# One instruction for the two sequences of a pair in the last stage of a two-layer block

## What was changed

In stage C, instructions that take no scalar of their own per token are issued once over both sequences of a pair, over adjacent tiles or PSUM banks, and signal once. The softmax scaling, four instructions with a scalar per row, becomes one multiply with the inverse sums broadcast. Instructions with a per-token scalar (exponentials, norms, roundings, squares with their sums, outputs) stay apart. DVE takes the variance base ahead of the maximum in the list. TensorE's products stay as they are; its waits go by pairs.

```diff
+        def both(first, n=BANK):
+            return psum[:, first * BANK:(first + PAIR) * BANK].rearrange("p (s d) -> p s d", s=PAIR)[:, :, 0:n]
...
             def c_residual(g):
-                for s, n in pair_seqs(g):
-                    pool.wait_ge(ffn1_scaled, n + 1)
-                    nc.gpsimd.tensor_tensor(seq(x_all, n), ffn1[s], seq(x_all, n), ALU.add).then_inc(x3_ready, 1)
+                pool.wait_ge(ffn1_scaled, g + 1)
+                nc.gpsimd.tensor_tensor(pair_of(x_all, g), ffn1_pair, pair_of(x_all, g), ALU.add).then_inc(x3_ready, 1)
...
             def c_prob(g):
-                for s, n in pair_seqs(g):
-                    act.wait_ge(pT_ready, n + 1)
-                    nc.scalar.activation(probT[s], attn_bank(s), ACT.Copy).then_inc(probT_ready, 1)
+                act.wait_ge(pT_ready, (g + 1) * PAIR)
+                nc.scalar.activation(probT_pair, bank(PAIR, PAIR * BANK), ACT.Copy).then_inc(probT_ready, 1)
...
             def c_relu(g):
-                for s, n in pair_seqs(g):
-                    act.wait_ge(up2_ready, n + 1)
-                    act.wait_ge(fly1_ready, n + 1)
-                    nc.scalar.activation(sq[s], up_bank(s), ACT.Relu).then_inc(relu_ready, 1)
+                act.wait_ge(up2_ready, (g + 1) * PAIR)
+                act.wait_ge(fly1_ready, g + 1)
+                nc.scalar.activation(sq_pair, bank(2 * PAIR, PAIR * BANK), ACT.Relu).then_inc(relu_ready, 1)
...
             def c_max(g):
-                for s, n in pair_seqs(g):
-                    dve.wait_ge(score_ready, n + 1)
-                    nc.vector.tensor_reduce(neg_max[s], attn_bank(s).rearrange("p (c k) -> p c k", c=KC), AX.X, ALU.max,
-                                            negate=True).then_inc(max_ready, 1)
+                dve.wait_ge(score_ready, (g + 1) * PAIR)
+                nc.vector.tensor_reduce(neg_max[:, :], bank(PAIR, PAIR * BANK).rearrange("p (r k) -> p r k", k=DIM), AX.X, ALU.max,
+                                        negate=True).then_inc(max_ready, 1)
...
             def c_softmax(g):
-                for s, n in pair_seqs(g):
-                    dve.wait_ge(inv_ready, n + 1)
-                    for c in range(KC):
-                        last = nc.vector.tensor_scalar(prob[s][:, c * DIM:(c + 1) * DIM], attn_bank(s, DIM, c * DIM),
-                                                       row_inv[:, s * KC + c:s * KC + c + 1], None, ALU.mult)
-                    last.then_inc(prob_ready, 1)
+                dve.wait_ge(inv_ready, g + 1)
+                nc.vector.tensor_tensor(prob_pair.rearrange("p (r k) -> p r k", k=DIM), bank(PAIR, PAIR * BANK).rearrange("p (r k) -> p r k", k=DIM),
+                                        row_inv[:, :].unsqueeze(2).to_broadcast([P, PAIR * KC, DIM]), ALU.mult).then_inc(prob_ready, 1)
...
             def c_square(g):
-                for s, n in pair_seqs(g):
-                    dve.wait_ge(relu_ready, n + 1)
-                    nc.vector.tensor_tensor(sq[s], up_bank(s), sq[s], ALU.mult).then_inc(sq_ready, 1)
+                dve.wait_ge(relu_ready, g + 1)
+                nc.vector.tensor_tensor(sq_pair, bank(2 * PAIR, PAIR * BANK), sq_pair, ALU.mult).then_inc(sq_ready, 1)
 
             def c_max_rq(g):
-                for s, n in pair_seqs(g):
-                    dve.wait_ge(had2_ready, n + 1)
-                    nc.vector.tensor_reduce(a2[:, ds(n, 1)], down_bank(s), AX.X, ALU.max, apply_absolute_value=True).then_inc(a2_ready, 1)
+                dve.wait_ge(had2_ready, (g + 1) * PAIR)
+                nc.vector.tensor_reduce(pair_cols(a2, g), both(3 * PAIR), AX.X, ALU.max, apply_absolute_value=True).then_inc(a2_ready, 1)
...
-                    (1, c_row_inv), (1, c_softmax), (2, c_max_xq), (2, c_x4_base), (4, c_out), (2, c_limit_xq), (2, c_unit_xq),
+                    (1, c_row_inv), (1, c_softmax), (2, c_x4_base), (2, c_max_xq), (4, c_out), (2, c_limit_xq), (2, c_unit_xq),
```

More of the change, by code:

```diff
@@ L150, in build @@
         num_t, den_t = (split(states[:, i * cells:(i + 1) * cells], KC * SPAN) for i in range(2))
-        log_den, recip, mix, x2 = ring("log_den", DIM), ring("recip", DIM), ring("mix", DIM), ring("x2", DIM)
+        log_den_all, recip_all, x2_all = (sb(name, [P, STREAMS * DIM]) for name in ("log_den", "recip", "x2"))
+        log_den, recip, x2 = (split(t, DIM) for t in (log_den_all, recip_all, x2_all))
+        mix = ring("mix", DIM)
         newton = log_den
@@ L160, in pair @@
             return [t[:, s * cols:(s + 1) * cols] for s in range(PAIR)]
-        qh = [t.bitcast(BF16) for t in pair(entries[:, :], HID1 // 2)]
+        qh_pair = entries[:, 0:HID1].bitcast(BF16).rearrange("p (c t) -> p c t", c=OC1)
         ffn1, xn, qT, v_t = x2[:PAIR], kn[:PAIR], log_den[:PAIR], ctx_t[:PAIR]
         x3_stats, x3_mv, x3_veps, x3_rstd = x_stats[:PAIR], x_mv[:, :PAIR, :], x_veps[:, :PAIR], x_rstd[:, :PAIR]
-        neg_max = pair(sb("neg_max", [P, PAIR * KC])[:, :], KC)
+        neg_max = sb("neg_max", [P, PAIR * KC])
         row_sum, row_inv = sb("row_sum", [P, PAIR * KC]), sb("row_inv", [P, PAIR * KC])
@@ L168, in build, with by_seq @@
         fold, x4T = kn[PAIR:], log_den[PAIR:]
-        xq, xqT = x2[PAIR:], [t[:, 0:P].bitcast(BF16) for t in ctx_t[PAIR:]]
+        xq = x2[PAIR:]
         sq, fly1, fly2, rq = (pair(z_all[:, i * PAIR * HID2:(i + 1) * PAIR * HID2], HID2) for i in range(4))
         rqT = [t.bitcast(BF16) for t in recip[:PAIR]]
+        prob_pair, probT_pair = entries[:, HID1:HID1 + PAIR * 2 * DIM], states[:, 0:PAIR * 2 * DIM]
+        ffn1_pair, qT_pair, x4T_pair = x2_all[:, 0:PAIR * DIM], log_den_all[:, 0:PAIR * DIM], log_den_all[:, PAIR * DIM:2 * PAIR * DIM]
+        fold_pair = kn_all[:, PAIR * DIM:2 * PAIR * DIM]
+        xq_flat = ctx_all[:, PAIR * DIM:PAIR * DIM + DIM].bitcast(BF16)
+        xqT = pair(xq_flat, DIM)
+        rqT_pair = recip_all[:, 0:PAIR * DIM].bitcast(BF16)
+        sq_pair, fly1_pair, fly2_pair = (z_all[:, i * PAIR * HID2:(i + 1) * PAIR * HID2] for i in range(3))
+        def by_seq(t):
+            return t.rearrange("p (s d) -> p s d", s=PAIR)
         ssq, g1_base, g1, a1, lim1, q1, f1, d1, g2, i2, a2, lim2, q2, f2, d2 = (
@@ L256, in down_bank, with pair_of @@
             return bank(3 * PAIR + s, n, at)
+        def both(first, n=BANK):
+            return psum[:, first * BANK:(first + PAIR) * BANK].rearrange("p (s d) -> p s d", s=PAIR)[:, :, 0:n]
+        def pair_of(t, g):
+            return t[:, ds(g * PAIR * DIM, PAIR * DIM)]
         def stage_c(engine, *work):
@@ L376, in c_fold @@
             def c_fold(g):
-                for s, n in pair_seqs(g):
[L379 to L382, removed]
+                pool.wait_ge(x4_ready, g + 2)
+                lo, hi = (by_seq(pair_of(x_all, g))[:, :, i * P:(i + 1) * P] for i in range(2))
+                nc.gpsimd.tensor_tensor(by_seq(fold_pair)[:, :, 0:P], lo, hi, ALU.add)
+                nc.gpsimd.tensor_tensor(by_seq(fold_pair)[:, :, P:DIM], lo, hi, ALU.subtract).then_inc(fold_ready, 1)
             def c_x4_rstd(g):
@@ L388, in c_fly1 @@
             def c_fly1(g):
-                for s, n in pair_seqs(g):
[L391 to L394, removed]
-            def c_fly2(g):
-                for s, n in pair_seqs(g):
[L398 to L403, removed]
+                pool.wait_ge(sq_ready, g + 2)
+                a, b = (t.rearrange("p (h l t) -> p h l t", h=2 * PAIR, l=2) for t in (sq_pair, fly1_pair))
+                nc.gpsimd.tensor_tensor(b[:, :, 0, :], a[:, :, 0, :], a[:, :, 1, :], ALU.add)
+                nc.gpsimd.tensor_tensor(b[:, :, 1, :], a[:, :, 0, :], a[:, :, 1, :], ALU.subtract).then_inc(fly1_ready, 1)
+            def c_fly2(g):
+                pool.wait_ge(fly1_ready, g + 2)
+                b, c = (t.rearrange("p (s h t) -> p s h t", s=PAIR, h=2) for t in (fly1_pair, fly2_pair))
+                nc.gpsimd.tensor_tensor(c[:, :, 0, :], b[:, :, 0, :], b[:, :, 1, :], ALU.add)
+                nc.gpsimd.tensor_tensor(c[:, :, 1, :], b[:, :, 0, :], b[:, :, 1, :], ALU.subtract).then_inc(fly2_ready, 1)
+            pool.sem_inc(fly1_ready, 1)
             stage_c(pool, (3, c_fly2), (0, c_residual), (2, c_x4_rstd), (0, c_x3_rstd), (1, c_fold), (2, c_fly1))
@@ L504, in c_hidden @@
             def c_hidden(g):
-                for s, n in pair_seqs(g):
-                    h = hid_v[:, :, ds(n * TOK, TOK)]
-                    nc.scalar.activation(h, h, ACT.Identity, bias=round_bias[:, :], scale=scale_col[:, 3:4]).then_inc(h_rounded, 1)
-            def c_query(g):
-                for s, n in pair_seqs(g):
-                    act.wait_ge(q_ready, n + 1)
-                    nc.scalar.activation(qT[s], bank(s, DIM), ACT.Identity, bias=qkv_bias[:, 0:1]).then_inc(qT_ready, 1)
@@ L514, in c_exp, with c_query @@
-            def c_exp(g):
-                for s, n in pair_seqs(g):
-                    act.wait_ge(max_ready, n + 1)
+                h = hid_v[:, :, ds(g * PAIR * TOK, PAIR * TOK)]
```

(111 more changed lines are left out.)

## The computation

```python
def reference(x, ctx, ...):
    x = x + wkv(w, u, layernorm(x), ctx)              # scan over the 128 tokens
    x = x + dyn_quant_ffn(layernorm(x), w1, b1, w2, b2)   # per-tensor int8 scales, gelu, 1024 wide
    q, k, v = QW @ layernorm(x) + Qb, KW @ ctx + Kb, VW @ ctx + Vb   # over tokens, per sequence
    x = x + swapaxes(softmax(q @ k.T) @ v)            # scores 256 x 256 in each sequence
    h = hbitlinear(layernorm(x), w_up)                # 256 -> 512
    return x + hbitlinear(square(relu(h)), w_down)    # 512 -> 256

def hbitlinear(x, w):
    return act_quant(fwht(x)) @ ternary(w).T          # scale of each token: its absolute maximum
```

## The kernel as it stood

| what | value |
|---|---|
| median of 3 runs | 285.31 us (284.74 to 287.06) |
| profiled execution | 285.21 us, span of the core 283.2 us |
| PE busy | 225.7 us (80%) |
| DVE busy | 218.0 us (77%), 554 instructions |
| ACT busy | 187.4 us (66%), 402 instructions |
| POOL busy | 138.9 us (49%), 241 instructions |
| stage C | from about 138 us to the end |

### Profiler output for the unedited kernel

One profiled execution on the slowest core, in us unless ns is written; L12 is line 12 of the kernel. 1 busy time (PEld: TensorE's weight loads), 2 busy tenths in 40 slices (PEclk: granted clock), 3 DMA queues, 4 the chain that ended last, 5 costly groups with the idle time before them and its releaser, 6 DMA issues.

```text
span 283.2 us, 5430 instructions
## 1 busy us (share of the span) xinstructions
PE 225.7 (80%) x1514; PEld 185.5 (65%) x1514; DVE 218.0 (77%) x554; ACT 187.4 (66%) x402; POOL 138.9 (49%) x241
## 2 busy tenths in 40 slices
PE   0699999999992399935569799989898998897564
PEld 0599899999991274313457587777776868685442
DVE  3359998998987569984787777979899898865641
ACT  2343768766763969996147858597786866868523
POOL 0300886877718300001225396866849395748370
PEclk9986989959989589985599979999999999999996
DMA  6992011100000000001001101001020201010111
GB/s 198 352 349 68 2 37 37 36 27 11 2 1 0 1 0 2 0 0 37 0 2 38 37 2 38 0 32 45 0 74 0 74 0 44 30 37 3 38 39 37
DMA packets 11874, 12.27 MB, mean 43 GB/s; under 512 B 1105, under 2 KB 11346, under 8 KB 11858
## 3 DMA queue, kind: packets, MB, share of 16 engines
q1 hardware_dynamic: 11136, 11.54, 12.1%
q10 hardware_dynamic: 722, 0.53, 0.7%
HBM read 7.87 MB, written 2.10 MB: 35 GB/s over the span
## 4 chain that ended last, share of the span: by engine, by line
PE 44%; DVE 28%; ACT 11%; POOL 7%; issue 6%; DMA 1%; DVEq 1%; POOLq 0%; ACTq 0%
DVE h_max L752 6%; ACT psum L518 4%; PE psum L1115 4%; PE psum L953 4%; PE psum L1074 4%; PE psum L939 4%; DVE entries L768 3%; PE psum L941 3%; PE psum L920 3%; PE psum L1090 3%; PE psum L1066 2%; PE psum L1129 2%; ACT hid L507 2%; PE psum L1045 2%; PE psum L954 2%
## 5 line engine op out<-in xcount | busy, mean ns | idle before, releaser
L371 POOL TENSOR_TENSOR x_all<-x,x_all 128x256 f32 (+1 forms) x16 | 11.4, 731 | 48.4 <-DVE x L774 48.2
L330 POOL TENSOR_TENSOR x_veps<-x_mv,ln_eps 128x2 f32<-128x2 f32 x24 | 6.5, 272 | 45.8 <-DVE x_mv L587 45.7
L518 ACT ACTIVATE psum<-psum,neg_max 128x256 f32<-128x256 f32 x32 | 14.2, 445 | 17.6 <-DVE neg_max L802 17.6
L953 PE MATMUL psum<-diag_bonus,entries 128*128 128x128 f32 x128 | 22.9, 287 | 0.0
L953 PEld LDWEIGHTS psum<-diag_bonus,entries 128*128 128x128 f32 x128 | 20.8, 205 | 0.0
L492 ACT ACTIVATE hid<-psum,vecs,s1x 128x1024 f32 x16 | 18.7, 1203 | 3.0 <-PE psum L1001 2.3
L1045 PE MATMUL psum<-w2T,entries 128*128 128x256 bf16 x128 | 17.7, 292 | 3.0 <-DVE entries L768 2.6
L507 ACT ACTIVATE hid<-hid,round_bias,scale_col 128x1024 f32<-128x1024 f32 (+1 forms) x16 | 19.1, 1262 | 0.9 <-DVE s2x_all L758 0.9
L332 POOL TENSOR_TENSOR x_rstd<-x_veps,minus_half 128x2 f32<-128x2 f32 x24 | 18.1, 754 | 1.9
L1058 PE MATMUL psum<-kT_all,log_den 128*128 128x256 f32 (+1 forms) x64 | 17.3, 417 | 1.5 <-ACT log_den L512 1.5
L752 DVE TENSOR_REDUCE h_max<-hid 128x1 f32<-128x1024 f32 x16 | 18.2, 1209 | 0.0
(11 more groups left out here) (163 smaller groups left out, 742.0 us busy)
## 6 DMA issues: line engine op xcount, KB each, us to landing
x_all<-in_x SPq DMA_DIRECT2D x4, 512.0 KB, 12.8
ctx_all<-in_ctx SPq DMA_DIRECT2D x16, 128.0 KB, 2.1
hid<-in_L_ffn_w SPq DMA_DIRECT2D x2, 1024.0 KB, 10.4
ctx_all<-v_all SPq DMA_DIRECT2D x16, 128.0 KB, 2.0
out<-x_all SPq DMA_DIRECT2D x16, 128.0 KB, 1.7
raw_tern<-in_up_t SPq DMA_DIRECT2D x1, 512.0 KB, 8.8
raw_tern<-in_down_t SPq DMA_DIRECT2D x1, 512.0 KB, 9.2
qkvT<-in_qkv_t ACTq DMA_DIRECT2D x1, 192.0 KB, 4.4
```

Source lines behind the costliest of these rows:

```text
L518: last = nc.scalar.activation(attn_bank(s, DIM, c * DIM), attn_bank(s, DIM, c * DIM), ACT.Exp, bias=neg_max[s][:, c:c + 1], accum_out=row_ ...
L953: mm(bank(b, P, c * P), entry[:, o + 1:o + 1 + TOK], diag_bonus[:, c, :], start=True, stop=False)
```

## Expected

The prediction took a closed chain of waits (exponentials, PE block, DVE block, score maximum) to set the step, no engine being full. Terms summed to some +1.2 us per step, +9 us over about eight full-step equivalents: 294.5 us, range 287 to 302.

## On the chip

Change in run time: +10.3%.

The changed kernel takes 315.65 us (median of 4 runs, 314.85 to 316.29) against 285.83 us of the kernel before beside it: 1.103 times as long, 95% interval 1.098 to 1.108. The forecast was 294.5 us, range 287 to 302: the direction held, the size was three times too small.

A forecast was written before the change was run, and what follows sets the result against it.

The forecast's parts named there:

- Slower, because most of the work saved on DVE lies off the chain: Stage C step: DVE may lose 1.4 us of work, counting only on the chain; slower by over 1%: 0.79.
- The rival, that DVE's own work rules the step: DVE block and issue gaps rule the step; 1.4 us saved on eight steps, 274 us; faster by over 1%: 0.09.
- About +1.2 us in a step: Steady step of the last stage: sum of lost hand-overs less what shorter work and fewer issues give back, some +1.2 us.
- at the maximum (forecast 0.6): Score maximum: exponentials start after the whole maximum, not after its first half, +0.6 us per step.
- around the copy of the turned probabilities (forecast 0.5): This copy must end before the value products begin, which in the kernel before start during it: +0.5 us per step.
- the maximum ahead of the second rounding: Its first half overlaps PE, 0.70 us in the chain; merged about 1.2 us: +0.5 us per step.
- the copies around the up projection: Copies before and after the up projection, ReLU included, delay the square by perhaps 0.2 us per step.
- forecast 0.6 with other items: Shorter x4 update and square, and fewer issues, give back about 0.6 us per step.
- Eight full-step equivalents, +9 us with fill and drain: Whole last stage: +1.2 us per step over about eight full-step equivalents makes +9 us, fill and drain included.

The follow-up runs named there:

- the first filling of the gaps: Changed kernel plus 106 unread identity products on TensorE, placed in eight gaps of fill and drain: 315.47 us, ratio 1.102 to the kernel before.

## Review

### Why the prediction was right in direction and wrong in size

The main cause: one instruction for two sequences signals when both are done, so the next engine, which used to begin on the first sequence while the second was worked on, now begins later. Where that instruction stands on the chain between engines, time that used to overlap is added. Most of the 30 us lies where the pipeline fills and drains: 9.25 us up to the second score maximum and 10.90 us behind the eighth, against 9.95 us for the six intervals between. Two runs show the cause. With the narrow instructions of before, but waits and signals by pair, the kernel took 329.1 us, longer than the changed one at 315.7 us and far from the 286 us of the kernel before. With seven instructions of the chain (score maximum, turned probabilities, query, turned input, ReLU, square, maximum of the second rounding) split again and all others merged, it took 292.4 us. The order of DVE's list is that of the changed kernel in both. So it is not the wide instruction itself that costs, nor the wide butterflies on POOL, which the second of these kernels keeps.

**Slower, because most of the work saved on DVE lies off the chain: right.** DVE's work in a step fell from 14.40 to 12.85 us, and the step grew from 16.18 to 17.55 us. The rival, that DVE's own work rules the step, would have made it shorter (274 us for the kernel). Of the 1.55 us saved, 0.41 us came back on the chain.

**About +1.2 us in a step: right in the sum, partly wrong in the terms.** Measured +1.37 us. From the start of the maximum to the end of the second Hadamard product the step lost 1.21 us (199.14 to 208.68 us before, 195.04 to 205.79 us after): 0.53 us at the maximum (forecast 0.6), 0.21 us at the copy of the turned input of the first Hadamard product (not forecast), 0.47 us around the copy of the turned probabilities (forecast 0.5). Behind it, to the start of the square, it lost 0.57 us (2.80 to 3.37 us), but not where the forecast put it. The forecast gave 0.5 us to the maximum ahead of the second rounding and 0.2 us to the copies around the up projection; in the trace the chain runs through that projection and its two copies, with 0.70 us, 1.08 us and 1.03 us, and the maximum runs beside it. From the square to the next maximum the merged work gave back 0.41 us (3.84 to 3.43 us; forecast 0.6 with other items). There the rounding of the hidden layer on DVE saved 0.89 us (2.11 to 1.22 us), and the small instruction behind it took 0.55 us more (0.68 to 1.23 us); neither was forecast. So the close sum is in part luck: the 0.5 us of a maximum that is not on the chain stood in for waits that were not forecast.

**Eight full-step equivalents, +9 us with fill and drain: wrong, and this is the step that failed.** The forecast multiplied the +1.2 us of a full step by eight and let that stand for fill and drain too. Six intervals between score maxima cost 9.95 us by themselves. The two ends, which the forecast put into the same sum, cost another 9.25 and 10.90 us. Merged in the loop alone, with the ends as before, the kernel took 293.6 us, close to the forecast of 294.5 us. In the loop a late hand-over is partly covered, since the engine that waits has other pairs to work on; at the ends it has few or none. This reading rests on busy shares (PE works 14.17 of the 17.55 us of a loop step, but 15.36 of the 28 us from 285 us on) and was not tested by itself. What the runs do show is that at the ends instructions count that are off the chain in the loop: with the seven split, the others still cost 3.0 us in the fill and 5.0 us in the drain, while the loop's step fell by 0.33 us. At the first pair the chain begins with ACT's rounding of the hidden layer, 2.10 us where 1.25 us stood, and DVE's, 1.24 us where 0.70 us stood. The end of the kernel shows the same. Chain of waits of the kernel after, last pair, from its square on (at POOLq, POOL's sequencer, the third butterfly runs):

```profile
293.10 1.24 DVE z_all L885
...
294.40 1.26 POOL z_all L410
295.67 1.22 POOL z_all L411
...
296.94 1.30 POOLq L73
298.23 1.23 POOL z_all L418
...
299.51 3.62 PE psum L1126 x16
...
303.16 1.24 DVE a L890
```

And the timeline of the kernel before for the same Hadamard product:

```profile
272.68 1.16 PE L1115 MATMUL psum<-cst,z_all 128*128 128x128 f32 x8 [1.07 <-POOL z_all L401]
...
274.05 1.16 PE L1115 MATMUL psum<-cst,z_all 128*128 128x128 f32 x8 [0.21 <-POOL z_all L401]
```

Before, PE transformed the first sequence while POOL still worked on the second, and 1.2 us of PE stood behind POOL's last butterfly. Now the products of both sequences, 16 records with 3.62 us, stand behind it.

**The clock: left out of the forecast.** The 3.62 us are also at TensorE's lower clock, as 1.78 us in the loop's chain show. With products that nobody reads in the gap ahead of it, the same work took:

```profile
295.34 2.06 PE psum L1133 x16
```

So of the 2.5 us lost at this place (1.16 to 3.62 us) about 1.6 us are clock and 0.9 us the late hand-over. The page's row of granted clock, kernel before and then after, in 40 slices:

```profile
PEclk9986989959989589985599979999999999999996
```

```profile
PEclk9978979699885999576789999999999999797965
```

The lower of the two levels (1.2 against 2.4 GHz) stands in both kernels where stage C begins. In the kernel after it lasts through more of the fill and comes back in the drain, behind gaps: after PE had waited 3.00 and 1.21 us for the softmax and its copy, value products took 3.75 us that take 1.97 us in the loop. With 53 unread products placed in eight gaps the granted clock from 152 to 160 us was 1.00 instead of 0.57, those value products took 1.97 us again, and the kernel took 310.7 us instead of 315.7 us. So about 5 us of the loss came by way of the clock: the late hand-over opened the gap, and the gap cost clock.

The Trainium skill, TensorE: Matmul & The Clock Gate, section "HAM oscillation — how this bites in real kernels", describes this pattern: waits between bursts of products, for DMA in its case, bring the array back to half rate, and the next burst starts slow. By that section, this trace agrees, here with waits for DVE and ACT: 3.75 against 1.97 us for one group of products.

The Trainium skill, VectorE: DVE Perf Modes, section "The TRN2 errata — SBUF-src ops pay a fixed extra latency per instruction", says that VectorE and ScalarE pay a fixed cost per instruction that reads SBUF, so that a large tile pays it once and many small ones pay it each time. By that section, the trace agrees for the engine alone: DVE's rounding of the hidden layer, from SBUF, took 1.29 us in two instructions with POOL idle (141.62 us of the kernel before) and 1.22 us in one. The kernel's time shows what such a saving is worth where another engine waits for the tile.

### What to carry to other kernels

Before two instructions are merged, look in the chain of waits for what begins between their two ends: if another engine begins there, the merge costs time, up to the length of the second half, and only a merge whose consumer starts late anyway is a gain (with those alone the step fell from 16.18 to 15.85 us, though the same merges cost 8.0 us at the two ends). Cost fill and drain by a walk of their own along their chain, not as fractions of a full step: with few pairs in flight nothing covers a late hand-over, and gaps there can bring the lower clock on top. Merging in the loop and splitting at the ends is possible where the steps of the ends are written out and semaphores count sequences. No run here did both at once, the harmless merges in the loop alone, so whether that beats the kernel before is open.

### What the runs showed of the hardware that was not expected

A product of fp32 operands, 128x128 by 128x128, stood as two records in the trace (212 records for 106 products), each about 0.11 us behind the one before it (32 in a row took 3.57 us). That is why the first filling of the gaps was twice as long as meant.

DVE's work and POOL's butterflies slow each other, and with the size of the instructions it shifts which instruction pays. Timeline of the kernel after:

```profile
210.30 1.22 DVE L786 TENSOR_SCALAR entries<-hid 128x2048 bf16 x1
210.47 2.18 POOL L410 TENSOR_TENSOR z_all<-z_all 128x512 f32<-128x512 f32 x1 [0.34 <-DVE z_all L885]
211.44 1.23 DVE L903 SCALAR_TENSOR_TENSOR d<-q,tern,g  x1
...
212.61 1.26 POOL L411 TENSOR_TENSOR z_all<-z_all 128x512 f32<-128x512 f32 x1
```

The merged rounding (L786) takes 1.22 to 1.23 us in every step, and the butterfly that starts beside it (L410) 2.18 instead of 1.26 us. DVE's next instruction (L903), two columns wide, then stands for 1.23 us and ends with that butterfly (212.67 and 212.65 us); in the drain, with POOL idle, it takes 0.20 to 0.21 us. So DVE pays too, one instruction later, and on the chain ahead of the next maximum. Per sequence, in the kernel before, each half of the rounding took 0.68 to 1.22 us, the butterflies beside them 1.17 instead of 0.72 us, and the same small instruction 0.68 us. What the two engines contend for, no run shows.
